# Sorting edge records by GpSimd scatters, with one-hots from 16-bit pairs and earlier zero stores, in a graph layer with mixture-of-experts feed-forward

## The chip, the cores and the metric

The kernel runs on one core of a Trainium2 chip. The metric is the time of one execution on the device in microseconds, as the median of three runs. The traces hold one profiled execution each, and times in them count from the start of its span.

## What is computed

10000 nodes with 512 features pass through two layers, each with a layer norm in front and a residual sum behind. The first is graph attention over 12500 edges (row, col), the second sends each node to one of 16 experts with room for 750 nodes each.

```python
HW = h @ W
s, t = HW @ a[:512, 0], HW @ a[512:, 0]
e = leaky_relu(s[row] + t[col], 0.2)
ex = exp(e - segment_max(e, row)[row])
att = ex / segment_sum(ex, row)[row]
agg = segment_sum(att[:, None] * h[col], row)
out = silu(agg) @ base_w.T + einsum('nip,oip->no', b_splines(agg), spline_w)
x = x + out
...
routes = argmax(softmax(norm(x) @ switch_w.T + switch_b))
buf = zeros((16, capacity, 512)).at[routes, pos].set(norm(x))
y = einsum('ecd,efd->ecf', buf, expert_w) + expert_b
```

The edges come sorted by col; the segment sums go by row, so the kernel sorts the edge records (row, col, score) by row first.

## The kernel before

The program runs phase after phase. A phase is one or more blocks; a block starts all engines together and ends when all are done, and within it semaphores order the engines. `P` is 128, `D` 512; `ET` = 98 tiles of 128 edges (12544 with the padding), `NT` = 80 tiles of nodes.

**Node stage** (`node_phase`). Computes s and t of each node. SP loads tiles of x (128 x 512, 256 KB) into eight buffers and reloads each in a loop when the tile in it is used up: TensorE has transposed it, or GpSimd has multiplied it (`product2`), and VectorE has its statistics and dot product. The loop makes nine turns of eight loads; TensorE works through 40 pairs of tiles.

**Sort** (`sort_phase`), three blocks. A counting sort with matrix products.

*Count block.* VectorE splits each index into high and low part (`high`, `low`), and makes one-hot rows of both with a compare against a ramp of numbers: `one_low` (98 x 128 numbers a partition, one for rows and one for cols) and `one_high` (98 x 80, also two), four instructions over all 98 tiles with 32-bit inputs and bf16 outputs. TensorE waits for the first two, then adds up a histogram over all 98 tiles (`histogram`, 98 products into `psC`). VectorE copies the histogram (`count`) and turns it into start positions. SP loads the indices, a copy of all rows on every partition (`rowb`) and four of nine weight pieces, and starts the first of eight stores that fill `slot_dram` with zeros.

*Rank block.* For each of the 98 tiles, TensorE looks up the start of each edge's row and the scores, VectorE updates the running starts, picks the looked-up values with the one-hots (`pick`: `first`, `score`) and counts equal rows ahead in the tile (`rank`). GpSimd has nothing to do. SP issues five more zero stores, each for the slots of two experts, 6144 KB.

*Move block.* The target position `pos` is `first + rank`. For each tile VectorE makes one-hots of the position, ScalarE scales them by row and col, and TensorE multiplies them so that `psV` collects all records in sorted order. VectorE copies that to `c.sorted`. SP issues the last two zero stores.

**The rest.** Softmax over the sorted edges, edge stage (GpSimd gathers rows of x by indirect DMA, `e_got`), layer stage with the spline products (1.8 ms, bound by TensorE; GpSimd scatters the normalized nodes into `slot_dram` and two numbers each into `meta_dram`), then the experts, which read `slot_dram`. `slot_dram` must be zero where no node lands, ahead of the layer stage.

The SP line of the node loop, the one-hots and the histogram, as they stand before:

```python
sp.dma_start(xt[b][:, :], x_t[bass.ds(k * U + U + b, 1), :, :].squeeze(0)).then_inc(x_loaded[b], 16)
...
dve.tensor_tensor(one_low[:, 0, :, :], wide(c.iota_f[:, :].unsqueeze(1), [P, ET, P]),
                  wide(low[:, 0, :].unsqueeze(2), [P, ET, P]), ALU.is_equal)
...
pe.wait_ge(step, 7)
```

Of the kernel before, what the change touches and what calls it, by code (L numbers as in the profile page):

```python
# [5 lines left out]
P = 128  # L6
N_NODES, D, N_EDGES = 10000, 512, 12500
CH = D // P
NT = 80
# [24 lines left out]
def wide(ap, shape):  # L34

    return ap.broadcast_to(shape)


def past(v):


    return max(v, 0) if isinstance(v, int) else v
# [65 lines left out]
def node_phase(nc, m, c, x, wt, a2):  # L108
# [5 lines left out]
    with ExitStack() as ctx, nc.Block() as block:  # L114
# [30 lines left out]
        K = NT // U  # L145

        @block.sync
        def _(sp):
            sp.dma_start(wt_sb[:, :, :], wt.rearrange("(c p) i -> p c i", p=P)).then_inc(w_loaded, 16)
            sp.dma_start(a_sb[:, :, :], a2.rearrange("(c p) k -> p c k", p=P)).then_inc(w_loaded, 16)  # L150
            for b in range(U):
                sp.dma_start(xt[b][:, :], x_t[b, :, :]).then_inc(x_loaded[b], 16)
            with sp.Fori(0, K - 1) as k:
                for b in range(U):
                    sp.wait_ge(dots_done, k * H + b // 2 + 1)
                    if b % 2 == 0:
                        sp.wait_ge(turned, k * H + b // 2 + 1)
                    else:
                        sp.wait_ge(product2_ready, k * H + b // 2 + 1)
                    sp.dma_start(xt[b][:, :], x_t[bass.ds(k * U + U + b, 1), :, :].squeeze(0)).then_inc(x_loaded[b], 16)  # L160

        @block.gpsimd
        def _(pool):
            pool.memset(mhalf[:, :], -0.5).then_inc(half, 1)
# [141 lines left out]
def sort_phase(nc, m, c, row, col, base_w, spline_w, slot_dram, meta_dram):  # L306
# [3 lines left out]
    with ExitStack() as ctx:  # L310
# [4 lines left out]
        payload = m.sb("payload", [P, 3, ET])  # L315
        rc, score = payload[:, 0:2, :], payload[:, 2, :]
# [18 lines left out]
        pos = m.sb("pos", [P, ET])  # L335
        posi = m.sb("posi", [P, ET], I32)
        poshi = m.sb("poshi", [P, ET], I32)
        pos_tile = m.sb("pos_tile", [P, ET])
        pos_lane = m.sb("pos_lane", [P, ET])
        B3 = 4  # L340
        tile_hot = [m.sb(f"tile_hot{b}", [P, ET]) for b in range(B3)]
        lane_hot = [m.sb(f"lane_hot{b}", [P, P]) for b in range(B3)]
        values = [m.sb(f"values{b}", [P, 3, P]) for b in range(B3)]
# [5 lines left out]
        psV = m.ps("psV", [ET, 3, P])  # L349
# [12 lines left out]
        with nc.Block() as block:  # L362
            turned, counted, summed = m.sem("turned"), m.sem("counted"), m.sem("summed")

            @block.sync
            def _(sp):
                sp.dma_start(nat[:, 0, :], row).then_inc(nat_loaded, 16)
                sp.dma_start(nat[:, 1, :], col).then_inc(nat_loaded, 16)
                sp.dma_start(rowb[:, :, :].rearrange("p t e -> p (t e)"),
                             row.rearrange("(o t) p -> o (t p)", o=1).broadcast_to([P, EP])).then_inc(row_bc, 16)  # L370

                load_weights(sp, c, base_w, spline_w, range(EARLY))
                sp.wait_ge(blank_ready, 2)
                sp.dma_start(meta_dram.rearrange("(p a) k -> p (a k)", p=P), blank[:, :]).then_inc(blank_stored, 16)
                clear(sp, 0, 2)
                sp.wait_ge(row_bc, 16)
# [7 lines left out]
            def _(dve):  # L384
# [4 lines left out]
                for b in range(U):  # L389
# [14 lines left out]
                dve.tensor_tensor(one_low[:, 0, :, :], wide(c.iota_f[:, :].unsqueeze(1), [P, ET, P]),  # L404
                                  wide(low[:, 0, :].unsqueeze(2), [P, ET, P]), ALU.is_equal)
                dve.tensor_tensor(one_high[:, :, 0, :], wide(c.iota_f[:, 0:NT].unsqueeze(1), [P, ET, NT]),
                                  wide(high[:, 0, :].unsqueeze(2), [P, ET, NT]), ALU.is_equal).then_inc(step, 1)
                dve.tensor_tensor(one_low[:, 1, :, :], wide(c.iota_f[:, :].unsqueeze(1), [P, ET, P]),
                                  wide(low[:, 1, :].unsqueeze(2), [P, ET, P]), ALU.is_equal)
                dve.tensor_tensor(one_high[:, :, 1, :], wide(c.iota_f[:, 0:NT].unsqueeze(1), [P, ET, NT]),  # L410
                                  wide(high[:, 1, :].unsqueeze(2), [P, ET, NT]), ALU.is_equal)
# [20 lines left out]
            def _(pe):  # L432
# [3 lines left out]
                pe.wait_ge(step, 7)  # L436
                V = 14

                def histogram(k):
                    for t in range(V):  # L440
# [14 lines left out]
        with nc.Block() as block:  # L455
            hist_done, hot_turned, hots_ready, looked_up, added = (
                m.sem(s) for s in ("hist_done", "hot_turned", "hots_ready", "looked_up", "added"))
            picked = m.sem("picked")
# [45 lines left out]
            @block.sync  # L504
            def _(sp):
                clear(sp, 2, 12)

            @block.vector
            def _(dve):
# [7 lines left out]

                def tile(t, b):
# [5 lines left out]
                    if not (isinstance(t, int) and t == 0):  # L524
# [3 lines left out]
                                             ALU.is_equal, ALU.mult, accum_out=rank[:, at])  # L528
# [4 lines left out]


        with nc.Block() as block:
            place_ready, lane_ready, values_ready, hot_ready, moved, all_moved = (
                m.sem(s) for s in ("place_ready", "lane_ready", "values_ready", "hot_ready", "moved", "all_moved"))
            s3 = m.sem("s3")

            @block.scalar  # L540
            def _(act):
                def tile(t, b):
                    act.wait_ge(lane_ready, t + 1)
                    act.wait_ge(moved, past(t - B3 + 1))
                    for j in range(2):
                        done = act.activation(values[b][:, j, :], lane_hot[b][:, :], ACT.Copy, scale=payload[:, j, bass.ds(t, 1)])
                    done.then_inc(values_ready, 1)

                turns(act, tile, B3)

            @block.vector
            def _(dve):
                dve.tensor_tensor(pos[:, :], first[:, :], rank[:, :], ALU.add).then_inc(s3, 1)
                dve.wait_ge(s3, 1)
                dve.tensor_copy(posi[:, :], pos[:, :]).then_inc(s3, 1)
                dve.wait_ge(s3, 2)
                dve.tensor_scalar(poshi[:, :], posi[:, :], 7, None, ALU.logical_shift_right).then_inc(s3, 1)
                dve.wait_ge(s3, 3)
                dve.tensor_copy(pos_tile[:, :], poshi[:, :]).then_inc(s3, 1)
                dve.wait_ge(s3, 4)  # L560
                dve.scalar_tensor_tensor(pos_lane[:, :], pos_tile[:, :], -float(P), pos[:, :], ALU.mult, ALU.add).then_inc(place_ready, 1)
                dve.wait_ge(place_ready, 1)

                def tile(t, b):
                    at = bass.ds(t, 1)
                    dve.wait_ge(values_ready, past(t - B3 + 1))
                    dve.tensor_scalar(lane_hot[b][:, :], c.iota_f[:, :], pos_lane[:, at], None, ALU.is_equal).then_inc(lane_ready, 1)
                    dve.wait_ge(moved, past(t - B3 + 1))
                    dve.tensor_scalar(tile_hot[b][:, :], c.iota_f[:, 0:ET], pos_tile[:, at], None, ALU.is_equal)
                    dve.tensor_scalar(values[b][:, 2, :], c.iota_f[:, :], pos_lane[:, at], score[:, at],  # L570
                                      ALU.is_equal, ALU.mult).then_inc(hot_ready, 1)

                turns(dve, tile, B3)
                dve.wait_ge(all_moved, 1)
                dve.tensor_copy(c.sorted[:, :, :], psV[:, :, :])

            @block.tensor
            def _(pe):

                pe.matmul(psV[:, :, :], zeros_row(c)[:, 0:ET], zeros_row(c)[:, :], start=True, stop=False)  # L580

                def tile(t, b):
                    pe.wait_ge(values_ready, t + 1)
                    pe.wait_ge(hot_ready, t + 1)
                    pe.matmul(psV[:, :, :], tile_hot[b][:, :], values[b][:, :, :], start=False, stop=False).then_inc(moved, 1)

                turns(pe, tile, B3)
                pe.matmul(psV[:, :, :], zeros_row(c)[:, 0:ET], zeros_row(c)[:, :], start=False, stop=True).then_inc(all_moved, 1)

            @block.sync  # L590
            def _(sp):
                clear(sp, 12, NEXP)
                sp.wait_ge(blank_stored, 16 * (1 + NEXP // 2))


def zeros_row(c):
    return c.zrow[:, :]
# [1114 lines left out]
def build(nc, x, row, col, wt, a2, base_w, spline_w, switch_w, switch_b, expert_w, expert_b, out):  # L1712
    with ExitStack() as ctx:
# [4 lines left out]
        c.swdge = m.sem("swdge", 2 + 2 + 2 + 4 + 4 + ST)  # L1718
        c.st = m.sb("st", [P, 2, NT])
        constants(nc, m, c)  # L1720
        node_phase(nc, m, c, x, wt, a2)
# [23 lines left out]
        slot_dram = nc.dram_tensor("slot_dram", [NSLOT, 2 * D], F32, kind="Internal").ap()  # L1745
# [4 lines left out]
        with ExitStack() as whole:  # L1750
# [3 lines left out]
            sort_phase(nc, m, c, row, col, base_w, spline_w, slot_dram, meta_dram)  # L1754
# [44 lines left out]
```

## Time and profile before

| what | us |
|---|---|
| median of three runs (2858.99 to 2864.84) | 2861.46 |
| the profiled execution | 2865.31 |
| its span in the trace | 2863.5 |
| node stage, TensorE's loop of 40 pairs | 24.8 to 123.4 |
| count block, from the first one-hot to the copy of the histogram | 135.2 to 177.9 |
| rank block | 181.5 to 273.4 |
| move block, to the end of the copy of `c.sorted` | 273.4 to 343.8 |

The profiled execution is 1.8 us longer than its span and 3.85 us (0.13%) above the median. The stage limits are read from the order of instructions in the trace, since stages follow each other with a stop of all engines between.

### The profile page before, as it was taken

What the parts mean: (1) busy time and instruction counts of PE and PEld (TensorE: products, weight loads), DVE (VectorE), ACT (ScalarE), POOL (GpSimd) and SP (SyncE); (2) the same over time, 40 slices, a digit from 0 to 9 for tenths busy, and PEclk for the clock granted to TensorE, in tenths of its full rate; (3) what the DMA queues carried; (4) which work ended last, traced back from release to release, by engine and by line L of the source; (5) the groups of instructions that cost most, each with busy time, mean ns of one, the idle gap of its engine ahead of it and who ended that gap; (6) DMA issues with size and microseconds to landing.
All of it is one profiled execution on the core that took longest, in us unless ns stands there. A gap on an engine that the chain in (4) does not pass through costs nothing. (4 is left out here: it accounts for less than half of the span.)

```text
span 2863.5 us, 44861 instructions
## 1 busy us (share of the span) xinstructions
PE 2582.6 (90%) x12601; PEld 1293.9 (45%) x12601; DVE 2306.0 (81%) x5101; ACT 1438.0 (50%) x2313; POOL 891.1 (31%) x968
## 2 busy tenths in 40 slices
PE   8779836649999999999999999999999999939997
PEld 7757412224444444444444444444444444414443
DVE  7899878857888888888888888888888888738885
ACT  4414734456666666666666666666666666301110
POOL 5600066511322222223222323322322222214444
PEclk6569967769999999999999999999999999969998
DMA  5688477720222222222222212111111111159997
GB/s 178 200 353 324 166 265 265 264 71 23 67 67 65 65 63 64 65 65 64 66 66 63 61 61 62 57 56 54 54 54 53 53 52 51 43 165 304 279 291 200
DMA packets 310476, 346.38 MB, mean 121 GB/s; under 512 B 209323, under 2 KB 209745, under 8 KB 309008
## 3 DMA queue, kind: packets, MB, share of 16 engines
q1 hardware_dynamic: 274512, 254.66, 29.1%
q0 software_dynamic: 35904, 91.03, 9.8%
q8 instruction: 24, 0.39, 0.1%
q14 instruction: 36, 0.29, 0.0%
HBM read 158.19 MB, written 164.01 MB: 113 GB/s over the span
## 5 line engine op out<-in xcount | busy, mean ns | idle before, releaser
L1206 PE MATMUL l_ps_out<-weights,l_f_hi 128*128 128x512 f16 x5056 | 1504.7, 379 | 0.0
L1206 PE MATMUL l_ps_out<-weights,l_f_lo 128*128 128x512 f16 x2528 | 958.5, 379 | 0.0
L1206 PEld LDWEIGHTS l_ps_out<-weights,l_f_hi 128*128 128x128 f16 x5056 | 489.1, 98 | 562.2 <-issue 1.1
L1257 ACT ACTIVATE work<-l_ps_agg,g_mid 128x512 f32<-128x512 f32 x316 | 201.5, 697 | 570.6 <-PE l_ps_agg L1198 570.6
L1150 POOL DMA_INDIRECT slot_dram<-work,l_place x79 | 82.2, 1040 | 1031.0 <-DVE l_place L1407 998.8
L1206 PEld LDWEIGHTS l_ps_out<-weights,l_f_lo 128*128 128x128 f16 x2528 | 247.3, 98 | 298.9 <-issue 0.8
L1615 PE MATMUL x_ps_y<-x_w_hi,x_hT 128*128 128x512 f16 x768 | 239.0, 384 | 23.8 <-issue 10.4
L1283 ACT CAST l_f_hi<-work 128x1024 f16<-128x1024 f32 x158 | 166.8, 1056 | 156.1 <-DVE work L1335 156.1
L1340 DVE TENSOR_TENSOR l_f_lo<-work,l_f_hi 128x1024 f16<-128x1024 f32 x158 | 192.6, 1219 | 16.9 <-ACT l_f_hi L1283 16.9
L897 PE MATMUL e_ps<-e_normal,e_weight 128*128 128x512 f32 x196 | 116.3, 758 | 98.4 <-issue 70.0
L1271 ACT ACTIVATE l_side<-l_ps_agg,g_mid 128x512 f16<-128x512 f32 x316 | 202.8, 709 | 0.0
L1335 DVE TENSOR_TENSOR work<-work 128x1024 f32<-128x1024 f32 x158 | 192.8, 1220 | 8.4
L1328 DVE TENSOR_TENSOR work<-work 128x1024 f32<-128x1024 f32 x158 | 192.2, 1216 | 2.7 <-ACT work L1278 2.7
L1329 DVE TENSOR_TENSOR work<-work 128x1024 f32<-128x1024 f32 x158 | 192.1, 1216 | 0.0
L1206 PE MATMUL l_ps_out<-spare,l_f_hi 128*128 128x512 f16 x632 | 188.0, 379 | 0.0
L1420 DVE SCALAR_TENSOR_TENSOR l_f_lo<-weights,l_f_hi 128x512 f16<-128x512 f32 x79 | 55.8, 706 | 163.4 <-ACT l_f_hi L1313 163.4
L1263 ACT ACTIVATE work<-work,g_mid 128x1024 f32<-128x1024 f32 x158 | 186.2, 1179 | 0.1
L1277 ACT ACTIVATE work<-work 128x1024 f32<-128x1024 f32 x158 | 169.3, 1072 | 28.8 <-DVE work L1324 28.8
L1278 ACT ACTIVATE work<-work 128x1024 f32<-128x1024 f32 x158 | 166.9, 1056 | 0.0
L1631 ACT ACTIVATE x_w_hi<-g_expert_w,x_scale 128x1024 f16<-128x1024 f32 x32 | 35.0, 1140 | 257.6 <-DVE x_scale L1664 257.6
L1585 POOL DMA_INDIRECT out<-x_o,x_write x96 | 99.4, 1035 | 165.1 <-DVE x_o L1686 123.5
L1615 PE MATMUL x_ps_y<-x_w_lo,x_hT 128*128 128x512 f16 x384 | 147.2, 383 | 0.0
(310 smaller groups left out, 4176.1 us busy)
## 6 DMA issues: line engine op xcount, KB each, us to landing
slot_dram<-s_cleared SPq DMA_DIRECT2D x8, 6144.0 KB, 36.2
part_dram<-e_part SPq DMA_DIRECT2D x98, 256.0 KB, 4.8
x_x<-slot_dram SPq DMA_DIRECT2D x96, 256.0 KB, 4.3
n_x<-in_x SPq DMA_DIRECT2D x80, 256.0 KB, 3.4
work<-in_x SPq DMA_DIRECT2D x79, 256.0 KB, 2.6
out<-weights SPq DMA_DIRECT2D x79, 256.0 KB
g_expert_w<-in_expert_w SPq DMA_DIRECT2D x16, 1024.0 KB, 6.9
weights<-in_spline_w SPq DMA_DIRECT2D x8, 1024.0 KB, 24.5
```

The lines of the kernel that those rows point to most:

```text
L1206: mm = pe.matmul(ps_out[b][:, :], lhs[b][:, f, cols], split_rows(c, rhs, ch, f), start=first and f == fs[0] and ch == 0 and part == 0, sto ...
L1257: done = act.activation(y[g][:, j, :], flat(ps_agg[b]), ACT.Abs, bias=c.mid[:, 2 * g + j:2 * g + j + 1], scale=20.0)
L1263: act.activation(y[g][:, :, :], y[g][:, :, :], ACT.Abs, bias=c.mid[:, HB:HB + 1]).then_inc(y_ready, 1)
L1271: done = act.activation(side[g][:, j, :], flat(ps_agg[b]), ACT.Sign, bias=c.mid[:, 2 * g + j:2 * g + j + 1], scale=20.0)
L1277: act.activation(a2[q][:, :, :], a[q][:, :, :], ACT.Square)
L1278: act.activation(b2[q][:, :, :], b1[q][:, :, :], ACT.Square, scale=2.0).then_inc(sq_ready, 1)
L1283: act.copy(f_hi[b][:, 2 * g:2 * g + 2, :], b2[g][:, :, :]).then_inc(hi_ready, 1)
L1328: dve.tensor_tensor(a2[q][:, :, :], a[q][:, :, :], a2[q][:, :, :], ALU.mult).then_inc(a3_ready, 1)
L1329: dve.tensor_tensor(b2[q][:, :, :], b1[q][:, :, :], b2[q][:, :, :], ALU.mult).then_inc(b3_ready, 1)
L1335: dve.tensor_tensor(b2[q][:, :, :], b2[q][:, :, :], a2[q][:, :, :], ALU.subtract).then_inc(n_ready, 1)
L1340: dve.tensor_tensor(f_lo[b][:, at, :], b2[g][:, :, :], f_hi[b][:, at, :], ALU.subtract).then_inc(lo_ready, 1)
L1615: g = pe.matmul(ps_y[j % 3][:, :], hT[q][:, CH * low + ch, :], rhs[h][:, ch, :], start=ch == 0 and part == 0, stop=ch == CH - 1 and part == 2)
```

## The change

1. The position `pos` is added two tiles at a time in the rank block (`place`), and GpSimd scatters the record of each tile (128 rows of three numbers, 12 bytes) to `sorted_dram` by an indirect DMA, 98 of them. When all have landed, SP loads `sorted_dram` into `moved`, and VectorE copies it to `c.sorted`. The move block is gone.
2. The one-hots are compared from bf16: the ramp is copied to bf16 once, and `low` and `high` are copied to bf16 with each value twice (`twice`), so that both inputs are read in pairs of neighbours. Those that the histogram needs are made in seven pieces of 14 tiles, and TensorE waits for each piece (`hot_ready`). The other two come after.
3. Zeros: the node loop stores a 256 KB tile of zeros behind each load, 72 in all, which covers the slots of six of 16 experts; the other ten (five stores of 6144 KB) are issued in the rank block.

```diff
@@ node_phase
+        half_tiles = slot_dram.rearrange("(n q) (h d) -> n (q h) d", q=P // 2, h=2)
+            sp.wait_ge(cleared_ready, 1)
                     sp.dma_start(xt[b][:, :], x_t[bass.ds(k * U + U + b, 1), :, :].squeeze(0)).then_inc(x_loaded[b], 16)
+                    sp.dma_start(half_tiles[bass.ds(k * U + b, 1), :, :].squeeze(0), cleared[:, :]).then_inc(cleared_stored, 16)
+            sp.wait_ge(cleared_stored, 16 * U * (K - 1))
@@ sort_phase, count block
-                clear(sp, 0, 2)
-                dve.tensor_tensor(one_low[:, 0, :, :], wide(c.iota_f[:, :].unsqueeze(1), [P, ET, P]),
-                                  wide(low[:, 0, :].unsqueeze(2), [P, ET, P]), ALU.is_equal)
...
+                dve.tensor_copy(ramp[:, :], c.iota_f[:, :])
+                for which, value in enumerate((low, high)):
+                    done = dve.tensor_copy(twice[:, which, :, :, :], wide(value[:, :, :].unsqueeze(3), [P, 2, ET, 2]))
+                done.then_inc(twice_ready, 1)
+                dve.wait_ge(twice_ready, 1)
+
+                def hot(out, n, which, j, at):
+                    count = at.stop - at.start
+                    return dve.tensor_tensor(out.rearrange("p t (a b) -> p t a b", b=2),
+                                             wide(ramp[:, 0:n].rearrange("p (a b) -> p a b", b=2).unsqueeze(1), [P, count, n // 2, 2]),
+                                             wide(twice[:, which, j, at, :].unsqueeze(2), [P, count, n // 2, 2]), ALU.is_equal)
+
+                for k in range(ET // V):
+                    at = slice(k * V, k * V + V)
+                    hot(one_low[:, 0, at, :], P, 0, 0, at)
+                    hot(one_high[:, at, 0, :], NT, 1, 0, at).then_inc(hot_ready, 1)
+                whole = slice(0, ET)
+                hot(one_low[:, 1, :, :], P, 0, 1, whole)
+                hot(one_high[:, :, 1, :], NT, 1, 1, whole).then_inc(step, 1)
...
-                pe.wait_ge(step, 7)
                 def histogram(k):
+                    pe.wait_ge(hot_ready, k + 1)
@@ sort_phase, rank block
-                clear(sp, 2, 12)
+                clear(sp, 6, NEXP)
+                sp.wait_ge(scattered, 16 * ET)
+                sp.dma_start(moved[:, :, :].rearrange("t p j -> t (p j)"),
+                             sorted_dram.rearrange("(t p) j -> t (p j)", p=P)).then_inc(sorted_loaded, 16)
+                sp.wait_ge(blank_stored, 16 * (1 + (NEXP - 6) // 2))
+
+            @block.gpsimd
+            def _(pool):
+                for t in range(ET):
+                    if t % 2 == 0:
+                        pool.wait_ge(pos_ready, t // 2 + 1)
+                    pool.nop(nofuse=True)
+                    pool.indirect_dma_start(sorted_dram, bass.IndirectOffsetOnAxis(pos[:, t:t + 1], 0), payload[:, t, :], None,
+                                            bounds_check=EP - 1, oob_is_err=False).then_inc(scattered, 16)
+                pool.wait_ge(scattered, 16 * ET)
...
+                def place(t):
+                    two = bass.ds(t, 2)
+                    dve.wait_ge(picked, t + 2)
+                    dve.wait_ge(ranked, t + 2)
+                    dve.tensor_tensor(pos[:, two], first[:, two], rank[:, two], ALU.add).then_inc(pos_ready, 1)
...
+                place(ET - 2)
+                dve.wait_ge(sorted_loaded, 16)
+                dve.tensor_copy(c.sorted[:, :, :].rearrange("t j p -> t p j"), moved[:, :, :])
-        with nc.Block() as block:
-            place_ready, lane_ready, values_ready, hot_ready, moved, all_moved = (
...
-                    pe.matmul(psV[:, :, :], tile_hot[b][:, :], values[b][:, :, :], start=False, stop=False).then_inc(moved, 1)
...
-                clear(sp, 12, NEXP)
```

SP's queue in the node loop before, one turn of it (L160 is the load of x):

```order
L160 ISA
L160 DMA n_x<-in_x 128x512
L155 REGISTER_ALU
L153 REGISTER_ALU
L153 COMPARE_AND_BRANCH
```

And of the change, from the head of the loop (L163 is the load, L164 the store of zeros):

```order
L163 ISA
L163 DMA n_x<-in_x 128x512
L164 ISA
L164 DMA slot_dram<-n_cleared 128x512
L163 ISA
```

Each of the 72 loads now has a store of the same size behind it in the same queue, and the next load stands behind that store.

VectorE in the count block before, from the last step of the split to the copy of the histogram:

```order
L402 TENSOR_SCALAR s_high<-s_high 128x196
L404 TENSOR_TENSOR s_one_low<-g_iota_f,s_low 128x12544
L406 TENSOR_TENSOR s_one_high<-g_iota_f,s_high 128x98x80
L408 TENSOR_TENSOR s_one_low<-g_iota_f,s_low 128x12544
L410 TENSOR_TENSOR s_one_high<-g_iota_f,s_high 128x98x80
L414 COPY s_count<-s_psC 128x80
```

And of the change; seven pairs as the two at L413 follow each other where the dots stand:

```order
L403 TENSOR_SCALAR s_high<-s_high 128x196
L405 CAST s_ramp<-g_iota_f 128x128
L407 CAST s_twice<-s_low 128x392
L407 CAST s_twice<-s_high 128x392
L413 TENSOR_TENSOR s_one_low<-s_ramp,s_twice 128x1792
L413 TENSOR_TENSOR s_one_high<-s_ramp,s_twice 128x14x80
...
L413 TENSOR_TENSOR s_one_low<-s_ramp,s_twice 128x12544
L413 TENSOR_TENSOR s_one_high<-s_ramp,s_twice 128x98x80
L426 COPY s_count<-s_psC 128x80
```

Three copies are new ahead of the one-hots, the first compare that TensorE waits for is a seventh as large, and the copy of the histogram keeps its place behind all of them.

GpSimd through the sort before, from the fills of the count block to the end of the phase (L60 clears semaphores):

```order
L380 MEMSET s_blank 128x192
L381 MEMSET s_cleared 128x1024
L362 UNCONDITIONAL_BRANCH
L57 UNCONDITIONAL_BRANCH
L60 ISA x22
```

And of the change:

```order
L381 MEMSET s_blank 128x192
L382 MEMSET s_cleared 128x1024
L362 UNCONDITIONAL_BRANCH
L525 UNCONDITIONAL_BRANCH
L531 DMA sorted_dram<-s_payload,s_pos 12544x3 x98
L466 UNCONDITIONAL_BRANCH
```

The 98 scatters stand alone on GpSimd in the rank block, which it spent idle before.

## Rows read from the trace of the kernel before

**Rows 1.** The page: its span.

```profile
span 2863.5 us, 44861 instructions
```

**Rows 2.** Busy time by stretches: node loop, count block, rank block, move block.

```profile
core 0: us, PE busy (x) PEld busy (x) DVE busy (x) ACT busy (x) POOL busy (x), PEclk, DMA share, GB/s
24.80:123.40 98.60, 98.58 (x480) 98.28 (x480) 89.77 (x244) 61.16 (x196) 79.14 (x67) 0.50 0.64 192
135.20:177.90 42.70, 17.46 (x98) 9.03 (x98) 42.70 (x4) 0.00 (x0) 0.00 (x0) 0.50 0.88 361
181.50:273.40 91.90, 90.01 (x686) 78.17 (x686) 86.11 (x686) 36.42 (x98) 0.00 (x0) 0.97 0.86 343
273.40:343.80 70.40, 67.90 (x200) 33.89 (x200) 65.20 (x302) 62.09 (x196) 0.00 (x0) 0.95 0.45 179
```

**Rows 3.** Timeline of VectorE, count block: start, duration, line, operation.

```profile
135.17 13.22 DVE L404 TENSOR_TENSOR s_one_low<-g_iota_f,s_low 128x12544 bf16<-128x12544 f32 x1
148.32 8.32 DVE L406 TENSOR_TENSOR s_one_high<-g_iota_f,s_high 128x7840 bf16<-128x7840 f32 x1
...
177.92 0.23 DVE L414 COPY s_count<-s_psC 128x80 f32<-128x80 f32 x1
```

**Rows 4.** Timeline of TensorE, count block: the first and the last histogram products.

```profile
156.69 3.92 PE L442 MATMUL s_psC<-s_one_high,s_one_low 128*128 128x80 bf16 x28 [23.53 <-DVE s_one_high L406]
...
172.70 4.62 PE L442 MATMUL s_psC<-s_one_high,s_one_low 128*128 x28 [0.40 <-issue]
```

**Rows 5.** Groups by line and form, VectorE, layer stage: busy us, mean ns.

```profile
L1346 DVE TENSOR_TENSOR l_f_hi<-l_f_hi,l_side 128x1024 f16<-128x1024 f16 x158 | 107.7, 681 | 0.0
L1328 DVE TENSOR_TENSOR work<-work 128x1024 f32<-128x1024 f32 x158 | 192.2, 1216 | 2.7 <-ACT work L1278 2.7
```

**Rows 6.** Groups by line and form, VectorE, rank block.

```profile
L527 DVE SCALAR_TENSOR_TENSOR s_junk<-s_rowb,s_payload,g_after 128x128 f32<-128x128 f32 x88 | 30.5, 346 | 0.0
```

**Rows 7.** Timeline of VectorE, end of the move block.

```profile
343.24 0.56 DVE L575 COPY g_sorted<-s_psV 98x384 f32<-98x384 f32 x1 [2.68 <-PE s_psV L588]
```

**Rows 8.** Timeline, edge stage: GpSimd's gathers beside VectorE's large instructions.

```profile
375.43 2.29 DVE L819 TENSOR_TENSOR weights<-weights 128x2048 f32<-128x2048 f32 x1 [7.00 <-ACT spare L919]
376.64 1.91 POOL L797 DMA_INDIRECT e_got<-in_x,g_col_l  x1 [0.30 <-issue]
377.76 2.29 DVE L821 SCALAR_TENSOR_TENSOR weights<-weights 128x2048 f32<-128x2048 f32 x1
378.85 2.02 POOL L797 DMA_INDIRECT e_got<-in_x,g_col_l  x1 [0.30 <-issue]
381.18 0.94 POOL L797 DMA_INDIRECT e_got<-in_x,g_col_l  x1 [0.30 <-issue]
```

**Rows 9.** GpSimd's scatters of L1585 and L1152: ns min/median/max, idle before, landing.

```profile
L1585 POOL DMA_INDIRECT out<-x_o,x_write x96: 981/983/1191, 2574.8 to 2847.7; - x96
...
L1152 POOL DMA_INDIRECT meta_dram<-l_meta,l_place x79: 968/992/1452, 737.2 to 2537.2; - x79
...
DMA to landing us min/median/max: 2.1/2.3/4.4
```

**Rows 10.** SP's loads of x in the node loop, L160: the same columns.

```profile
L160 SPq DMA_DIRECT2D n_x<-in_x x72: 332/333/422, 26.2 to 111.9; - x72
...
DMA to landing us min/median/max: 2.5/3.3/4.4
```

**Rows 11.** Timeline of VectorE and TensorE, the last pair of the node loop.

```profile
116.77 1.26 DVE L205 BATCH_NORM_STATS2 n_stats<-n_x 128x6 f32<-128x512 f32 x2
...
119.11 1.09 PE L255 MATMUL n_psT<-g_ident,n_x 128*128 128x128 f32 x4
```

**Rows 12.** Short stretches: loads of x queued up, zero stores, edge stage.

```profile
8.00:10.00 2.00, 0.00 (x0) 0.00 (x0) 1.29 (x7) 0.00 (x0) 0.00 (x0) 1.00 1.04 378
200.00:210.00 10.00, 9.87 (x79) 8.65 (x78) 9.71 (x80) 4.10 (x11) 0.00 (x0) 1.00 1.02 403
430.00:440.00 10.00, 6.40 (x14) 2.49 (x12) 8.14 (x30) 3.92 (x7) 7.80 (x8) 0.84 0.93 305
```

More of the change, by code:

```diff
@@ L105, in _, with node_phase @@
                                base=0, pattern=[[1, P]], channel_multiplier=-1)
-def node_phase(nc, m, c, x, wt, a2):
+def node_phase(nc, m, c, x, wt, a2, slot_dram):
     U = 8
@@ L145, in node_phase @@
         K = NT // U
+        cleared, cleared_ready, cleared_stored = m.sb("cleared", [P, D]), m.sem("cleared_ready"), m.sem("cleared_stored")
+        half_tiles = slot_dram.rearrange("(n q) (h d) -> n (q h) d", q=P // 2, h=2)
         @block.sync
@@ L160, in _ @@
                     sp.dma_start(xt[b][:, :], x_t[bass.ds(k * U + U + b, 1), :, :].squeeze(0)).then_inc(x_loaded[b], 16)
+                    sp.dma_start(half_tiles[bass.ds(k * U + b, 1), :, :].squeeze(0), cleared[:, :]).then_inc(cleared_stored, 16)
+            sp.wait_ge(cleared_stored, 16 * U * (K - 1))
         @block.gpsimd
         def _(pool):
+            pool.memset(cleared[:, :], 0.0).then_inc(cleared_ready, 1)
             pool.memset(mhalf[:, :], -0.5).then_inc(half, 1)
@@ L303, in _, with sort_phase @@
             scores(NT // 2 - 1, 1)
-def sort_phase(nc, m, c, row, col, base_w, spline_w, slot_dram, meta_dram):
+def sort_phase(nc, m, c, row, col, base_w, spline_w, slot_dram, meta_dram, sorted_dram):
     U = 2
@@ L314, in sort_phase @@
         natf = m.sb("natf", [ET, 2, P])
-        payload = m.sb("payload", [P, 3, ET])
-        rc, score = payload[:, 0:2, :], payload[:, 2, :]
+        payload = m.sb("payload", [P, ET, 3])
+        rc, score = payload[:, :, 0:2].rearrange("p t j -> p j t"), payload[:, :, 2]
+        twice = m.sb("twice", [P, 2, 2, ET, 2], BF16)
+        ramp = m.sb("ramp", [P, P], BF16)
         rci = m.sb("rci", [P, 2, ET], I32)
@@ L334, in sort_phase @@
         first = m.sb("first", [P, ET])
[L335 to L343, printed above, removed]
+        pos = m.sb("pos", [P, ET], U32)
+        moved = m.sb("moved", [ET, P, 3])
         psC = m.ps("psC", [P, NT])
@@ L362, in sort_phase @@
         with nc.Block() as block:
-            turned, counted, summed = m.sem("turned"), m.sem("counted"), m.sem("summed")
+            turned, counted, summed, twice_ready, hot_ready = (
+                m.sem(s) for s in ("turned", "counted", "summed", "twice_ready", "hot_ready"))
+            V = 14
             @block.sync
@@ L403, in _ @@
                 dve.wait_ge(split_ready, 1)
-                dve.tensor_tensor(one_low[:, 0, :, :], wide(c.iota_f[:, :].unsqueeze(1), [P, ET, P]),
-                                  wide(low[:, 0, :].unsqueeze(2), [P, ET, P]), ALU.is_equal)
[L406 to L411, printed above, removed]
+                dve.tensor_copy(ramp[:, :], c.iota_f[:, :])
[15 more added lines that the diff above has]
+                hot(one_high[:, :, 1, :], NT, 1, 1, whole).then_inc(step, 1)
                 dve.wait_ge(counted, 1)
@@ L457, in sort_phase @@
                 m.sem(s) for s in ("hist_done", "hot_turned", "hots_ready", "looked_up", "added"))
-            picked = m.sem("picked")
+            picked, ranked, pos_ready = m.sem("picked"), m.sem("ranked"), m.sem("pos_ready")
+            scattered, = swdge(c, 1)
+            sorted_loaded = m.sem("sorted_loaded")
             def turns(eng, tile, buffers=U):
@@ L527, in tile @@
                     dve.scalar_tensor_tensor(junk[:, b, 0:P], rowb[:, at, :].squeeze(1), rc[:, 0, at], c.after[:, :],
-                                             ALU.is_equal, ALU.mult, accum_out=rank[:, at])
+                                             ALU.is_equal, ALU.mult, accum_out=rank[:, at]).then_inc(ranked, 1)
+                    if b == 0 and not (isinstance(t, int) and t == 0):
+                        place(t - 2)
                 turns(dve, tile)
@@ L532, in _ @@
                 pick(ET - 1, 1)
-        with nc.Block() as block:
-            place_ready, lane_ready, values_ready, hot_ready, moved, all_moved = (
[L537 to L584, printed above, removed]
-                    pe.matmul(psV[:, :, :], tile_hot[b][:, :], values[b][:, :, :], start=False, stop=False).then_inc(moved, 1)
[L587 to L591, printed above, removed]
-                clear(sp, 12, NEXP)
-                sp.wait_ge(blank_stored, 16 * (1 + NEXP // 2))
@@ L1717, in build @@
         c.ones, c.ident, c.tri, c.after = (m.sb(s, [P, P]) for s in ("ones", "ident", "tri", "after"))
-        c.swdge = m.sem("swdge", 2 + 2 + 2 + 4 + 4 + ST)
+        c.swdge = m.sem("swdge", 1 + 2 + 2 + 2 + 4 + 4 + ST)
         c.st = m.sb("st", [P, 2, NT])
         constants(nc, m, c)
-        node_phase(nc, m, c, x, wt, a2)
+        slot_dram = nc.dram_tensor("slot_dram", [NSLOT, 2 * D], F32, kind="Internal").ap()
+        node_phase(nc, m, c, x, wt, a2, slot_dram)
         row_dram = nc.dram_tensor("row_dram", [ET, P], F32, kind="Internal").ap()
@@ L1744, in build @@
         part_dram = nc.dram_tensor("part_dram", [EP + P, D], F32, kind="Internal").ap()
-        slot_dram = nc.dram_tensor("slot_dram", [NSLOT, 2 * D], F32, kind="Internal").ap()
+        sorted_dram = nc.dram_tensor("sorted_dram", [EP, 3], F32, kind="Internal").ap()
         meta_dram = nc.dram_tensor("meta_dram", [NSLOT, 2], F32, kind="Internal").ap()
@@ L1753, in build @@
             c.weights = memory("weights", range(EARLY))
-            sort_phase(nc, m, c, row, col, base_w, spline_w, slot_dram, meta_dram)
+            sort_phase(nc, m, c, row, col, base_w, spline_w, slot_dram, meta_dram, sorted_dram)
             c.weights += memory("weights", range(EARLY, NPC))
```

2 lines of the change are left out of this document (removed).

## The prediction

> **What bounds the kernel now.** I first cut the span [rows 1] into stretches and read the busy time of each engine in each [rows 2]. The change touches three of them and leaves the rest (softmax, edges, layer, experts) as it is, so the question is what ends each of the three. In the node loop TensorE is busy for the whole 98.6 us (at the lower granted clock, 0.50), the other engines are not, and the DMA engines are at 0.64 with 192 GB/s. In the count block VectorE is busy for all of 42.7 us with four instructions, TensorE for 17.5. In the rank block TensorE and VectorE are both near full (90.0 and 86.1 of 91.9 us), GpSimd does nothing. In the move block TensorE, VectorE and ScalarE all have over 60 of 70.4 us. DMA is busy in the sort but ends nothing there: its share falls to 0.45 in the move block, whose zero stores are over well before its end.
>
> The timeline of the count block shows the order on VectorE: the first two one-hots take 13.22 and 8.32 us, the copy of the histogram starts at 177.92, right behind the fourth [rows 3]. TensorE sits idle for 23.5 us until the second one-hot is there, then needs from 156.69 to 177.32 [rows 4]. So the block is two chains of one length: both halves have to shrink for it to become shorter.
>
> **Count block.** Three copies are new: 128 and twice 392 numbers, at the 1.054 ns of a number that the 12544 of 13.22 us took [rows 3] 0.96 us, with a wait 1.1. Whether bf16 inputs in pairs go faster no row of this block shows. The nearest is a product of two 16-bit tiles: 681 ns for 1024 numbers where the 32-bit one takes 1216 [rows 5], a saving of 0.52 ns a number. That leaves 0.53 ns a number and 0.14 us of fixed cost. A piece is then 1792 numbers in 1.09 us and 1120 in 0.73, together 1.8; seven are 12.7; the two whole ones 6.8 and 4.3. VectorE is done at 135.2 + 1.1 + 12.7 + 11.1 = 160.1. TensorE can start at 138.1 and needs its 20.6 us, plus some 0.7 for seven waits (estimate): 159.4. The copy of the histogram moves from 177.9 to 160.1: **-17.8 us**. The bounds: TensorE's chain allows no more than -18.5. If the pairs, which repeat and step in short runs of two, go at 1.054 ns after all, the seven pieces take 23 us and the whole ones 21.5, done at 180.8: +2.9. I take the first, because the inputs of the nearest row have the same width and count of operands.
>
> **Rank and move block.** Before they take 162.3 us, from 181.5 to the end of the copy at 343.8 [rows 2, 7]. The whole move block goes, some 300 instructions of VectorE, and nothing else waited for them. In its place VectorE has 49 additions of two numbers (0.16 to 0.3 us each, estimate: 8 to 15 us on 91.9) and GpSimd 98 scatters. GpSimd becomes the engine that ends last. A scatter takes 983 to 992 ns where it goes to the output or to the two-number table [rows 9], with 0.30 us idle ahead [rows 8]: 1.29.
>
> To this comes a wait on VectorE. Two gathers took 1.91 and 2.02 us beside instructions of 2.29 us with two inputs in SBUF, where the one after took 0.94; each ended about 0.8 us after the VectorE instruction in whose time it had started (L819 at 377.72, L821 at 380.05) [rows 8]. In the rank block the one large instruction of that kind is the rank count, 346 ns in each tile [rows 6] of 0.94 us, so that about a third of the scatters start within it and wait half of it: 0.06 on the mean, 1.34 in all. The Trainium skill states this as a rule (SBUF — State Buffer, section Who interferes with whom): a VectorE instruction with two SBUF inputs takes a port that it shares with GpSimd, and a GpSimd instruction that reads SBUF is held until the other has ended. The trace agrees, with the 1.91 and 2.02 us; by the rule alone the wait could be the full 346 ns each time, and the sum 2858 (the third rival below).
>
> The first scatter can go after three tiles, about 4 us into the block. So: 4 + 97 x 1.34 + 1.0 for the last = 135; landing 2.3, as the rows of 8 bytes of L1152 [rows 9], 137.3; then SP's load of 150 KB, 2.5 to 4.4 for 256 KB of x [rows 10], taken as 2.8; the copy 0.56 [rows 7]: 140.7 for 162.3, **-21.6 us**. The bounds: with 0.945 + 0.30 for each, 131.4 or -30.9; with each held up by the full 346 ns and 4.4 for landing and for load, 172.5 or +10.2. Five zero stores in place of seven run beside the scatters; 31.5 MB at 403 GB/s [rows 12] are 78 us, over long before 135. VectorE's 107 us are hidden behind GpSimd's 135, and the zero stores too.
>
> **Node loop.** Per turn of four pairs, 9.86 us, it now moves eight loads and eight stores of 256 KB, 4.19 MB: 425 GB/s. The queue moved 378 GB/s when loads of x lay queued in it, and 403 with zero stores [rows 12]. A turn would last 11.1 or 10.4 us, nine turns 11 or 5 us more. Some of it is slack: the last load is issued at 111.8, lands 3.3 later [rows 10], and VectorE wants that tile at 117.4 (the second of a pair started at 116.77), TensorE is 2.3 us behind VectorE [rows 11]: 2.3 + 2.3 = 4.6 us. That gives +0.4 to +6.5, and nothing if loads and stores together pass more than either; I take **+4 us**. SP's own issue, 0.33 us each [rows 10], is 16 x 0.4 = 6.4 us of a turn (with 0.08 of register work, estimate) and fits. The Trainium skill speaks against this part (DMA: Bandwidth & Descriptors, section Specifications): it gives about 358 GB/s as what HBM allows a core. By that a turn is 11.7 us and the loop 12 us longer, the sum 2834; the 403 GB/s of the trace is above it, so I keep the row. GpSimd's fill of the zero tile falls in its wait at the start.
>
> **The sum.** -17.8 - 21.6 + 4 = -35.4 us. The profiled execution took 2865.3 (its span 2863.5 and 1.8 around it), so it would take 2829.9; the median of the runs shown is 3.85 lower, and from it the same sum gives **2826 us**.
>
> **Rivals.**
> - *The pairs bring nothing.* For it: no row shows such an access; against it: the 16-bit products. The count block gets 2.9 us longer in place of 17.8 shorter: 2847.
> - *The node loop is bound by DMA outright.* For it: in the edge stage, where rows of 2 KB are read and stored side by side, the queues show 305 GB/s at a share of 0.93 [rows 12], 328 at full share. A turn then takes 12.8 us, the loop 26 - 4.6 = 22 more, 18 beyond my term: 2844. Against it: that stage does not keep the queue full.
> - *Each scatter is held up by a whole rank count.* GpSimd and VectorE could fall into step, as both run in fixed rhythms. 1.63 us a scatter, 172.5 for the block: 32 more, 2858, which is no change. In part (1.45) 2837.
> - *Slower: GpSimd's scatters are the new bottleneck at over 1.7 us each.* The place is the rank block. At the 1.96 + 0.30 of the two gathers that were held up [rows 8], 98 scatters make the block 231 us, 69 longer than rank and move together, and the kernel takes 2861.5 + 69 - 17.8 + 4 = 2916. It decides from 1.70 us a scatter: 4 + 97 x 1.70 + 1 + 2.3 + 2.8 + 0.6 = 176, what both blocks took plus the 13.8 that the other terms leave. Against it: no VectorE instruction there is as long as 2.29 us.
> - *All at the good end:* -18.5, -30.9 and nothing lost in the node loop: 2812.
>
> **How the numbers follow.** My forecast 0.50 (its own range 2812 to 2840), the pairs bring nothing 0.10, the node loop 0.15, each scatter held up 0.12 (half of it at no change), slower 0.07, the good end 0.06. The time is that of the forecast, 2826. The range leaves out the slower case, the upper half of the scatters held up and some tails, and takes in the others: 2808 to 2850. 0.2% is 5.7 us, about what a measurement of this kernel can tell from no change: faster 0.50 + 0.10 + 0.15 + 0.06 + 0.06 = 0.87, the same 0.06, slower 0.07.
>
> **What would show it.** The one-hot pieces at 1.1 and 0.7 us (if 2.0 and 1.3, the pairs bring nothing); the histogram copied about 25 us after the first one-hot; scatters at a start-to-start time of 1.34 us, with idle time ahead of them put down to issue, not to VectorE; the sorted copy about 141 us after the rank block began; TensorE's loop of pairs at 2.45 us with idle time put down to loads of x only near the end; DMA in the node stage above 380 GB/s. The prediction is wrong if scatters start over 1.5 us apart, if pieces take twice the time, or if the node loop grows by over 10 us.

## The result and the profile after

The changed kernel took 2835.36 us (median of four runs, 2828.59 to 2836.94), the kernel before 2861.89 in the same series: a ratio of 0.990, 95% interval 0.9884 to 0.9916, or 26.5 us faster. The forecast was 2826 us, 35.4 less than before. The profiled execution is the fastest of the four:

```profile
span 2826.8 us, 43753 instructions
```

Busy time of the changed kernel by stretches: node loop, count block, three pieces of the rank block. They answer to [rows 2].

```profile
core 0: us, PE busy (x) PEld busy (x) DVE busy (x) ACT busy (x) POOL busy (x), PEclk, DMA share, GB/s
24.80:127.00 102.20, 100.60 (x472) 98.45 (x472) 92.29 (x243) 60.51 (x195) 72.54 (x67) 0.50 0.98 370
139.10:164.20 25.10, 17.98 (x98) 9.13 (x98) 23.19 (x19) 0.00 (x0) 0.00 (x0) 0.50 0.89 363
200.00:240.00 40.00, 39.58 (x277) 32.62 (x277) 38.32 (x297) 14.51 (x39) 30.56 (x32) 1.00 1.05 242
...
290.00:299.00 9.00, 0.00 (x0) 0.00 (x0) 0.00 (x0) 0.00 (x0) 6.87 (x8) 0.50 0.36 97
```

The node loop is longer and the DMA engines are full in it. The count block takes 25.1 us where it took 42.7. In the last row GpSimd is the only engine at work: VectorE's part of the rank block ended at 270, the scatters at 299. The 242 GB/s beside them was not foreseen; the same stores moved 403 at the same share before [rows 12].

VectorE in the count block (answers to [rows 3]):

```profile
139.91 1.09 DVE L413 TENSOR_TENSOR s_one_low<-s_ramp,s_twice 128x1792 bf16<-128x1792 bf16 x1
140.92 0.73 DVE L413 TENSOR_TENSOR s_one_high<-s_ramp,s_twice 128x1120 bf16<-128x1120 bf16 x1
...
151.49 6.69 DVE L413 TENSOR_TENSOR s_one_low<-s_ramp,s_twice 128x12544 bf16<-128x12544 bf16 x1
158.09 4.24 DVE L413 TENSOR_TENSOR s_one_high<-s_ramp,s_twice 128x7840 bf16<-128x7840 bf16 x1
164.20 0.24 DVE L426 COPY s_count<-s_psC 128x80 f32<-128x80 f32 x1 [1.87 <-PE s_psC L453]
```

The pieces take the 1.09 and 0.73 us that were forecast. The idle time in the last row is new: TensorE, not VectorE, ends the block by 1.9 us.

The end of the rank block, timeline of all engines (answers to [rows 7]):

```profile
296.77 0.97 POOL L531 DMA_INDIRECT sorted_dram<-s_payload,s_pos  x1 [0.30 <-issue]
298.04 0.97 POOL L531 DMA_INDIRECT sorted_dram<-s_payload,s_pos  x1 [0.30 <-issue]
303.33 0.35 SPq L521 DMA_DIRECT2D s_moved<-sorted_dram  x1
306.27 0.55 DVE L570 COPY g_sorted<-s_moved 98x384 f32<-98x384 f32 x1 [36.59 <-DMA s_moved<-sorted_dram]
...
313.46 0.22 DVE L620 MEMSET a_shift<- 98x196 f32 x1 [6.65 <-PEq L55]
```

Scatters start 1.27 to 1.28 us apart (1.284 on the mean over the 98); SyncE's load goes out 4.3 us after the last one's end, when it has landed. Then 6.65 us pass between the sorted copy and the softmax's first instruction, where the kernel before needed 2.03. The instructions of the engines' queues at the end of this block (line, queue, operation, duration in ns, start) say why:

```profile
L466 POOLq DRAIN  x1: 8065/8065/8065, 303.5 to 303.5; - x1
...
L466 DVEq DRAIN  x1: 566/566/566, 306.3 to 306.3; - x1
```

GpSimd waits for the scatters until 303.3, then drains for 8.07 us, to 311.6; the others are done at 306.9. At the end of the move block before, where GpSimd had issued nothing, its drain took 34 ns.

The second profile of the same kernel (after_again below) has the same drain, 8.07 us from 302.9, but a later sorted copy. Its timeline, and SyncE's wait at the end of the block:

```profile
308.73 0.55 DVE L570 COPY g_sorted<-s_moved 98x384 f32<-98x384 f32 x1 [39.69 <-DMA s_moved<-sorted_dram]
...
SPq L466 <- DMA slot_dram<-s_cleared: 5.2, 1, 5.2
```

From the issue of the load to the copy it is 6.0 us there, 2.9 in the first profile, and the gap to the softmax is 3.60 us. The zero stores were still running: by the DMA records most of their packets are through by 293 to 297, but some six 4 KB packets of 160 ns go on in each us, as many as one of the 16 DMA engines would move (estimate), until 305.4 in the first profile and 307.9 in the second. GpSimd's drain ends later than that in both, so the block is equally long (149.3 and 149.4 us in the table).

**By stages**, in us, from the traces (TensorE's first transpose of x, the sort's first cast, the copy of the histogram, the softmax's first VectorE instruction, the end). The last column is code that no edit touches:

| kernel | node stage | count | ranks and move | rest |
|---|---|---|---|---|
| before | 107.4 | 45.7 | 167.9 | 2517.7 |
| changed | 112.7 | 28.2 | 149.3 | 2513.3 |
| changed, second profile | 112.1 | 28.2 | 149.4 | 2519.4 |
| hots_alone | 106.6 | 28.0 | 167.4 | 2520.9 |
| zeros_back | 107.1 | 28.1 | 191.9 | 2515.2 |
| no_end_wait | 113.3 | 28.1 | 145.2 | 2517.3 |
| wide_rows | 113.7 | 28.5 | 146.2 | 2522.8 |
| deferred | 113.2 | 17.1 | 146.8 | 2516.7 |
| deferred_wide | 112.6 | 17.5 | 145.5 | 2513.9 |
| half_node | 107.9 | 17.4 | 145.6 | 2523.0 |

The three stages of the change repeat within 1 to 2 us, the rest varies by 10: the spread of whole runs is made there. The change is worth +5.3 - 17.5 - 18.6 = -30.8 us in its stages, inside the interval of the measured gain (24 to 33). The profiled execution was 36.7 faster because its rest was 4.4 shorter and its start 1.5.

### The profile page after: what moved, and what is told of

The parts are those of the page before. It is cut to its first block and busy times, and to the rows that moved or that the text cites. A ratio compares the mean times of both kernels' runs of the same rounds, so it can differ in the third digit from the quotient of the medians.

```text
span 2826.8 us, 43753 instructions
## 1 busy us (share of the span) xinstructions
PE 2522.8 (89%) x12401; PEld 1263.4 (45%) x12401; DVE 2231.1 (79%) x4866; ACT 1375.2 (49%) x2117; POOL 974.0 (34%) x1067
```

## Experiments

Times are medians; "before" ran beside each series (2862.6 to 2863.2). In the first series the theory was: the block after the ranks is bound by the scatters, the stores suffer from them, and GpSimd's drain adds its end.

**hots_alone**: the one-hots of the change put into the kernel before, nothing else.

> The kernel before with the bf16 one-hots in pieces alone; the move by matrix products and the zero stores stay where they were. If the changed kernel's count block gained by itself (42.75 us before, 25.1 us in the changed kernel's trace), this is 17.7 us faster than before, 2844 us, TensorE's products end about 2 us after VectorE's last one-hot, and the rank block stays as long as it was. Rival: the work beside the count block (weight loads and two experts' zero stores, which had 42.75 us and now have 25) takes part of it back in the rank block: a gain under 10 us.

Measured 2845.4, ratio 0.9943 (0.9929 to 0.9958): 17.6 faster. The rank and move blocks kept their length (167.4 for 167.9). The term is shown by itself.

**zeros_back**

```diff
-  sp.dma_start(half_tiles[...], cleared[:, :])   # node loop
+  clear(sp, 0, 2)      # count block
-  clear(sp, 6, NEXP)   # rank block
+  clear(sp, 2, NEXP)
```

> The changed kernel with the node stage's 72 zero stores taken out again, so that all 16 experts' zeros (50.3 MB) are stored in the sort, two in the count block and 14 beside the ranks. Theory: beside scatters the stores move only 240 GB/s, so about 31 MB are stored by the last scatter and some 16 MB are left, which take 40 us more at 403 GB/s: the block ends 23 to 28 us later by its zero stores, the node stage gives back 4 us of that: 2855 to 2862 us, about the kernel before. Rival, as the forecast had it: the stores move 403 GB/s beside the scatters as well, 119 us in all, hidden under 135 us of scatters: 2831 us, 4 us faster than the changed kernel.

Measured 2865.6, ratio 1.001 (0.9997 to 1.0023). SyncE's timeline shows the price:

```profile
277.20 42.29 SPq L355 DMA_DIRECT2D slot_dram<-s_cleared  x2
319.53 14.74 SPq L520 DMA_DIRECT2D s_moved<-sorted_dram  x1
347.93 0.55 DVE L569 COPY g_sorted<-s_moved 98x384 f32<-98x384 f32 x1 [83.89 <-DMA s_moved<-sorted_dram]
```

The scatters end at 293, the stores hold SyncE until 319.5, and the load of the records then stands behind them too. From 337 to 347 the DMA engines move only 27 GB/s at a share of 0.06, as much as one of 16 engines would (estimate): the load waits for the last packets of the stores. The node stage gives 5.6 us back and ranks and move lose 42.6, 15 more than I had counted for the stores. So with rows of 12 bytes the stores in the node stage are what lets the scatters pay; the forecast had them hidden anyway.

**zeros_behind**: the five stores moved behind the load of the records.

> The changed kernel with the rank block's five zero stores (31.5 MB) issued after the load of the sorted records in place of ahead of the scatters, so that the scatters run alone. If the scatters slow the stores, then the DMA share beside the scatters is about 0.4, the stores alone move about 400 GB/s (78 us), the last scatter lands in about 2.3 us in place of 4.3, and the scatters keep their 1.28 us: some 2835 + 76 = 2911 us. Rival: the stores are slow by themselves in this place (240 GB/s): 131 us, 2964 us, and a DMA share near 0 beside the scatters.

One run, 2903.45. Scatters alone, then stores alone:

```profile
200.00:240.00 40.00, 39.51 (x277) 32.51 (x276) 38.31 (x298) 14.53 (x39) 30.56 (x32) 1.00 0.03 1
...
320.00:360.00 40.00, 0.00 (x0) 0.00 (x0) 0.00 (x0) 0.00 (x0) 0.00 (x0) 0.50 1.02 415
```

Alone, the scatters take a DMA share of 0.03, not the 0.4 that I expected, and the stores move 415 GB/s. Together they had 242 at a share of 1.05. By the DMA records a 4 KB packet of the stores takes 161 ns on the mean alone (320 to 360 here) and 277 beside the scatters (200 to 240 in the changed kernel). The scatters don't use the engines up; they make the stores' packets slow. Without stores the last scatter landed in 2.0 us, and the scatters kept their 1.284.

**no_end_wait**

```diff
-                pool.wait_ge(scattered, 16 * ET)
```

> The changed kernel without GpSimd's own wait for all scatters at the end of its list (SyncE waits for them before it loads the records). In the changed kernel's trace GpSimd passes that wait at 303.3 us and then drains for 8.07 us, to 311.6 us, while the last other engine is done at 306.8. Theory: the drain takes some 82 ns for each of the block's 98 indirect transfers and needs no landing, so it starts at 299 and ends near 307: 4.3 us faster than the changed kernel, 2831 us. Rival: the drain counts from the landing of the last scatter: it gets 4.3 us longer, and the time stays 2835 us.

Measured 2833.25, ratio 0.9903 (0.9888 to 0.9917): 2 us below the changed kernel, less than these runs can tell apart. The stage shows it, 145.2 for 149.3.

```profile
L466 POOLq DRAIN  x1: 23792/23792/23792, 285.9 to 285.9; - x1
```

The queue reached the drain at 285.9, ahead of its engine, and left it at 309.7, 8.5 us after the last scatter's end (301.2) and 4.0 after its landing (305.7): the drain doesn't count from the landing, and the rival falls.

**after_again**, the changed kernel once more:

> The changed kernel itself once more, beside the kernels of this call, to see how far its executions spread: 2831 to 2839 us, by its first four (2828.6 to 2836.9).

2834.85 (2827.86 to 2841.67), ratio 0.9902 (0.9882 to 0.9922).

**wide_rows**

```diff
-        payload = m.sb("payload", [P, ET, 3])
+        payload = m.sb("payload", [P, ET, 16])   # words 3 to 15 zero
-        sorted_dram = nc.dram_tensor("sorted_dram", [EP, 3], F32, ...
+        sorted_dram = nc.dram_tensor("sorted_dram", [EP, 16], F32, ...
```

> The changed kernel with rows of 64 bytes in place of 12 (13 of the 16 words are zeros): the same 98 scatters of 128 rows, the payload set to zero beforehand by GpSimd, the sorted records loaded as 0.8 MB. In the changed kernel the stores beside the scatters move 240 GB/s, and a packet of 4 KB takes 286 ns on average where it takes 160 ns with the scatters out of its way. Theory: the short rows are what disturbs the memory, so with whole 64-byte rows the stores come back to 350 GB/s or more and end by 265 us; the time stays within 4 us of the changed kernel, since the scatters' 1.28 us bound the block either way (the longer load costs 1 to 2 us, the shorter landing gives 2 back). Rival: it is the number of rows, whatever their length: 240 GB/s and stores to 293 us as before.

2837.36, ratio 0.9905 (0.9886 to 0.9924), and the stores have their rate back:

```profile
200.00:240.00 40.00, 39.55 (x278) 32.50 (x276) 38.32 (x297) 14.54 (x40) 30.56 (x32) 1.00 1.02 370
...
260.00:280.00 20.00, 10.44 (x75) 8.59 (x72) 11.46 (x90) 3.73 (x10) 15.31 (x16) 0.88 0.03 7
```

As many rows, over five times the bytes, and a 4 KB packet takes 177 ns (200 to 240): it is the 12-byte rows that slow the stores, not the number of rows. Whether it is their length or that they lie closer together in `sorted_dram` was not separated. The stores were over by 260, and the last scatter landed in 1.15 us for 4.32; GpSimd's wait ended that much sooner, and the stage is 3.1 us shorter than the changed kernel's, which the medians don't show.

**deferred** (histogram written out; second one-hots 7 tiles at a time in the rank loop; no end wait; one zero store earlier):

```diff
-                histogram(0)
-                with pe.Fori(1, ET // V - 1) as k:
+                for k in range(ET // V - 1):
                     histogram(k)
...
+                def later(k, n):    # vector, rank loop, once in 8 tiles
+                    at = bass.ds(k * 7 + 14, 7)
+                    hot(dve, one_low[:, 1, at, :], P, 0, 1, at, 7)
+                    hot(dve, one_high[:, at, 1, :], NT, 1, 1, at, 7).then_inc(later_ready, 1)
```

> The changed kernel with four edits: the histogram's 98 products written out in place of a loop, the second set of one-hots (whole: 6.69 + 4.24 us on VectorE in the count block) made in pieces in the rank loop, where VectorE has 0.24 us to spare per tile, no end wait on GpSimd, and one zero store issued at the end of the count block. The count copy then follows the seven pieces and the last 14 products: it comes 15 to 16 us after the ramp's copy in place of 25.1. If the scatters bound what follows: 10 us less from that and 4 from the drain: 2821 us. Rival: the zero stores, 31.5 MB at 240 GB/s behind weight loads that now spill over into the rank block, end after the last scatter and hold up the load of the records: only 3 to 8 us less, 2827 to 2832 us.

2829.95 (2820.54 to 2832.63), ratio 0.9883 (0.9866 to 0.99). By its trace the stages gain 13 us on the changed kernel, the medians say 5. In that trace, of the fastest run, the last scatter ended at 291.1 and the last packet of the stores at 298.0, just ahead of the copy at 298.9; whether they ended later in the slower runs is open.

**deferred_wide**: deferred with 64-byte rows.

> The kernel deferred with 64-byte rows as well. If wide rows give the stores their rate back, the zero stores are out of the way and the whole 14 us show: 2821 us. If they don't, it is the kernel deferred or 1 to 3 us slower, for the longer load.

2820.76, ratio 0.9854 (0.9836 to 0.9873): the 14 us. The histogram's copy follows the first set directly, without idle time:

```profile
154.16 0.73 DVE L356 TENSOR_TENSOR s_one_high<-s_ramp,s_twice 128x1120 bf16<-128x1120 bf16 x1
154.82 0.23 DVE L428 COPY s_count<-s_psC 128x80 f32<-128x80 f32 x1
```

**half_node**: deferred_wide with a zero store behind every second load of the node loop (36 for 72), the other experts' in the sort.

> The kernel deferred_wide with half of the node stage's zero stores: 36 in place of 72 (9.4 MB, three experts), the other 13 experts' zeros (40.9 MB) stored in the sort, where 64-byte rows leave the stores 370 GB/s. Theory: the node stage's price is the bytes that it adds to loads which need the engines themselves; with 36 stores the loop wants 320 GB/s and gives its 6 us back (first load to the sort's first cast 107 us in place of 112.6), and the sort's stores end by 270 us, ahead of the last scatter at 283: 2814 to 2815 us. Rivals: a store costs the loop the same whatever the total, so 3 us come back: 2818 us; or the stores end after the scatters and give it back: 2821 us or more.

2818.66 (2813.68 to 2819.65), ratio 0.9835 (0.9821 to 0.9849), the lowest median, 16.7 us below the changed kernel. Whether the 2.1 us below deferred_wide are a gain the medians can't tell, as the intervals overlap; by stages it is 4.7 us shorter. Node loop and rank block:

```profile
24.80:122.00 97.20, 96.48 (x472) 96.39 (x471) 88.04 (x243) 60.75 (x198) 78.36 (x68) 0.50 0.89 292
200.00:240.00 40.00, 36.04 (x231) 30.99 (x230) 35.56 (x251) 12.28 (x33) 30.56 (x32) 0.87 1.02 371
```

The node stage takes 107.9 us, 0.9 above its mean without stores (107.0), where 72 stores cost 5 to 8 in the nine profiles with them. No instruction waits for a load of x in this loop, while 29 do in the changed kernel. So the price does not go by the number of stores; that it comes from bytes beyond what the queue can move fits the waits, and no other test was made of it.

**scatter_twice**: after the 98 scatters and their landing, the same 98 again.

> The changed kernel with every scatter issued twice: after the 98, and a wait until they have landed, the same 98 again with the same records and places. Theory on the bound: the scatters are 1.277 us apart whatever runs beside them, so the block gets 125 + 4 us longer. Theory on the drain: it takes 82 ns for each indirect transfer that its block issued, so it takes 16 us in place of 8.07: together 2835 + 129 + 8 = 2972 us. Rival: the drain has a fixed length of 8 us in a block with many indirect transfers: 2964 us, and the second pass, with nothing beside it, may be faster than 1.277 us if the first was held up by VectorE or by the stores.

One run, 2968.9. The second pass and its drain:

```profile
L536 POOL DMA_INDIRECT sorted_dram<-s_payload,s_pos x98: 970/971/978, 306.4 to 432.9; - x98
```

```profile
L466 POOLq DRAIN  x1: 6840/6840/6840, 436.4 to 436.4; - x1
```

With VectorE idle, and from 312 on no stores, the scatters are not faster: 1.304 us from start to start on the mean, with one idle time of 3.04 us among them, which is unexplained, and 1.276 without it. The theory of the drain falls: 196 transfers, 6.84 us and not 16. Nor is it fixed: the block of the layers, with 237 transfers, drains for 2.76.

**static_hist**: the histogram written out, alone.

> The changed kernel with the histogram's 98 products written out and no other edit. In the changed kernel's trace a group of 14 in the loop takes 3.5 us and one written out 1.11 us, and the count copy waits 1.87 us for TensorE after VectorE's last one-hot. Theory: TensorE then ends before VectorE does, the count copy comes 23.2 us after the ramp's copy in place of 25.1, and the whole is 1.9 us faster, less than one run can tell. Rival: the loads of the 98 weights are what takes 3.5 us per group, and the wait stays.

One run, 2833.93. The idle time ahead of the copy is gone, and the count stage takes 26.2 us for 28.2:

```profile
160.74 4.23 DVE L413 TENSOR_TENSOR s_one_high<-s_ramp,s_twice 128x7840 bf16<-128x7840 bf16 x1
164.89 0.23 DVE L426 COPY s_count<-s_psC 128x80 f32<-128x80 f32 x1
```

## Why the prediction came out as it did

- **Count block, -17.8.** Measured -17.5, and -17.6 alone. The bf16 rate taken from a product of two 16-bit tiles held. Under it two steps missed in opposite directions, so that the block's 25.1 us came near my 24.9 in part by luck. VectorE needed 23.2 us from the ramp's copy to its last one-hot where I had 24.9, mostly as each instruction starts about 0.08 us before the one ahead of it has ended, which I had not counted. TensorE's chain (22.45 us for my 21.3) ends the block, not VectorE; static_hist shows that the loop was the reason.
- **Rank and move block, -21.6 to the sorted copy.** Measured 139.0 us for my 140.7, and 142.2 in the second profile. Under that sum single steps missed both ways: 1.284 us a scatter for my 1.34 (5 us less), the first scatter after 5.7 us and not 4, landing 4.3 and not 2.3 (2.0 where no stores ran, in zeros_behind), and the load 2.9 or 6.0 for my 2.8. The hold-up by VectorE is not there, 971 ns beside it and without it. The rule that I cited (the Trainium skill, SBUF — State Buffer, section Who interferes with whom), put on the scatters as I did, would have had up to 346 ns on each. The trace of this block does not agree with that use of it, and the third rival falls. No run shows what held the two gathers up.
- **What the sum lacked.** GpSimd's drain: the gap to the softmax grew from 2.03 to 6.65 us. In the second profile the copy is later and the gap 3.60, but the block ends with the drain all the same. This term was not in my list, and with it the block and its gap gave -18.6; no_end_wait, where the drain starts ahead of the landing, has 4.1 us less. The trace of before has a drain of 9.6 us at the end of its edge stage, behind 98 gathers, which the sum left out; there SyncE was done later still, at 586.1 for 582.3.
- **"78 us, over long before 135".** Wrong: 125 us for most of it, from 168 to 293, because of the 12-byte rows beside them, and the last packets only at 305.4 or 307.9, past the last scatter. They held up the landing and in the second profile the load. That the block got no longer by the load is luck, as GpSimd's drain ended later; and the stores were this short only because the node stage had taken six experts, as zeros_back shows.
- **Node loop, +4.** Measured +5.3 and +4.7, within its bounds (+0.4 to +6.5); the seven other profiles with 72 stores have +5.2 to +7.5, one of them past the bound. New waits for loads of x are in it (GpSimd 12.3 us, VectorE 4.7 in all), from 38 us on and not only near the end as I had it, and over the loop the queue moves 370 GB/s where I had wanted over 380. From 60 to 100 us the trace has 405 GB/s, above the figure of about 358 of the Trainium skill (DMA: Bandwidth & Descriptors, section Specifications) that would have made it +12. The same page gives that figure for two cores streaming at once, and this kernel runs on one. That the sum by it, 2834, lies near the measured time is chance, as the loop did not take that long.
- **The rivals.** With the pairs a piece takes 1.09 and 0.73 us and not 2.0 and 1.3, the node loop grew by 5 us and not by 22, and no scatter takes over 1.31 us.

Measured by stages the change is worth 30.8 us, not 35.4: 3.0 of the difference is the block after the ranks with its drain, 1.3 the node loop, 0.3 the count. The last 4.3 us down to the medians' 26.5 lie within the spread of the untouched rest. Open are the drain's length, why the last packets of the stores come so late, and why the edge stage was some 3 us shorter in the profiles of the changed kernel than before (216.1 and 216.5 for 219.5).

## What to carry to other kernels

Cost a block to its barrier, not to its last instruction: a GpSimd that issued indirect transfers can be the last to leave. Before counting a transfer as hidden at a rate from elsewhere, ask what runs beside it, since short rows can slow a full queue while their own share is nothing (0.03 here); padding them cost nothing that these runs show. And when an engine off the path has slack in the next block, as VectorE had beside the scatters, move there what the present block does not need.

## What the runs showed of the hardware

- 128 scattered rows of 12 bytes in each 1.28 us cut 4 KB stores from 415 to 242 GB/s; as rows of 64 bytes they left 370.
- A scatter costs GpSimd 971 ns and 0.30 us ahead of the next whether its rows have 12 or 64 bytes, beside VectorE and the stores or without either; the first of the block took 1.31 us.
- GpSimd's drain at the end of a block, with a wait for the landing ahead of it, took 8.07 us after 98 scatters, 6.84 after 196, and 34 ns where it had issued nothing.
- Fourteen bf16 products of 128x80 took 3.5 us in a loop with register slices and 1.1 us written out, with TensorE at its lower granted clock (0.50).
